# Low half of the gated values on POOL, preparations of batches 0 and 1 moved ahead, third score banks, kept units

### What does this kernel compute?

```python
# layer 0
h = x * (scale[:, None, :] * rsqrt(mean(x*x) + EPS)); val, gate = split(h @ up_w.T, 2)
h = val * gelu(gate); x = act_quant(h) @ weight_quant(down_w).T + x
# layer 1: weights of each batch from a hypernetwork
x = x + relu(x @ Wd_b.T + bd) @ Wu_b.T + bu
# layer 2
x = ((x - mean) * rsqrt(var + EPS) * weight + bias + tar_bias) * weight + bias
# layer 3: 16 heads of 32
a = gamma * rmsnorm(x) + beta; q, k, v = a @ W_q.T, a @ W_k.T, a @ W_v.T
x = x + a_alpha * ((softmax(scale * q @ k.T) @ v) @ W_o.T)
f = gamma2 * rmsnorm(x) + beta2
x = x + f_alpha * (silu(f @ gate_w.T) * (f @ hidden_w.T) @ out_w.T + out_b)
```

### What was edited?

1. The preparation of batch 0 runs in the last batch of `layer0`, spread over its j steps (`first_prep`, on PE, ACT, DVE; sums on POOL). `x_next` is handed over to the second block as `sq`.
2. The head of `layers123` starts with the fp16 halves of that value, by feature chunk, and q. Steps 0 to 5 of the preparation of batch 1 stand among the projections (`HEAD`); the rest of it is at earlier slots of step 0.
3. Up to the end of step 0 each order of scores takes turns in three banks; the third ones are the two of the FFN.
4. `g_low` goes from DVE to POOL; `product` then waits for `g_lo_done` where it waited for `g_hi_done`.
5. In step 7, 4 of 24 FFN units of batch 6 are kept for its boundary.
6. The loops over batches 1 to 6 are written out. In `layer0`, squares, sums and norm of batch 1 come earlier in batch 0.

```diff
+NORM_FIRST, NORM_REST = (5, 7), (11, 13)
 # layer0
-        x_next = sb("x_next", [P, C, S])
+        x_next = t["x_next"]
+                def first_prep(j):                      # on PE, called for each j of batch 7
+                    if j == 3:
+                        for c in range(C):
+                            mm = nc.tensor.matmul(ps_hy[:, 0, :], first_wbs[:, c * P:(c + 1) * P], x_next[:, c, :],
+                                                  start=(c == 0), stop=(c == C - 1))
+                    if j in (4, 5):
+                        for c in (2 * j - 8, 2 * j - 7):
+                            nc.tensor.matmul(ps_hy[:, 1 - c % 2, :], first_wbs[:, D + c * P:D + (c + 1) * P], rstd[:], ...)
+                    if j == 7:
+                        nc.tensor.matmul(ps_hy[:, 1, :], t["ones"][:], sumsq[:], start=True, stop=True)
+                    if j in (10, 14):
+                        for i in range(4):
+                            mm = nc.tensor.matmul(ps_hy[:, 0, i:i + 1], sumsq[:, i * P:(i + 1) * P], t["ones"][:, 0:1], ...)
+                    if j in (11, 15):
+                        for i in range(4):
+                            mm = nc.tensor.matmul(ps_hy[:, 1, i * P:(i + 1) * P],
+                                                  inv0_col[:, i:i + 1].broadcast_to((P, P)), t["ident"][:], ...)
...
                 for g in range(4):
                     quantise(NB - 1, g)
+                first_scale(1)
                 for c in range(C):
                     y_chunk(NB - 1, c, ps_u[:, c, :])
 # layers123
+ALONE_PREP_AT = [None] * (MEAN_STEP + 1) + [3, 6, 16, 19]
+ALONE_HIGH_AT = 26
+HEAD = [("q", (0, 1, 2, 3)), ("prep", (0,)), ("k", (0, 1)), ("prep", (1, 2)), ("k", (2, 3)), ("prep", (3, 4)),
+        ("v", (0, 1)), ("prep", (5,)), ("v", (2, 3))]
+HELD = 4
-def ffn_end(tau):
-    return FFN_FIRST + (FFN_MM - FFN_FIRST) * (tau + 1) // (2 * NSLOT)
+def ffn_end(tau, last=False):
+    end = FFN_MM - (HELD * UNIT_MM if last else 0)
+    return FFN_FIRST + (end - FFN_FIRST) * (tau + 1) // (2 * NSLOT)
-        sq = sb("sq", [P, C, S])
+        sq = t["x_next"]
+        banks = {"s": [ps_s[:, 0, :], ps_s[:, 1, :], ps_f[:, 0, :]], "t": [ps_t[:, 0, :], ps_t[:, 1, :], ps_f[:, 1, :]]}
 # POOL
+                def g_low(n, tau, last=False):
+                    for e in events_in(tau - 2, last):
+                        if event_kind(e)[0] == "hidden":
+                            j = event_kind(e)[1]
+                            pool.wait_ge(g_hi_done, NJ * n + j + 1)
+                            nc.gpsimd.tensor_tensor(g_lo[:, j % 8, :], g[:, j % 2, :], g_hi[:, j % 8, :], ALU.subtract)\
+                                .then_inc(g_lo_done, 1)
 # PE
+                def last_boundary(b):
+                    def held(k):
+                        ffn(b, b - 1, k * UNIT_MM, (k + 1) * UNIT_MM)
+                    held(20)
+                    turn(b, GROUPS - 1, True)
+                    held(21)
+                    for key in ("turn_hi", "turn_lo"):
+                        wait_emptied(pe, b, (key, GROUPS - 1))
+                    project(b, "o", LAST_O, True)
+                    held(22)
+                    sum_squares(b)
+                    held(23)
                 pe.wait_ge(presets, 2)
-                for k in range(PREP_STEPS):
-                    prep(None, 0, k)
-                pe.wait_ge(a_done, 1)
-                for i, name in enumerate("qkv"):
-                    project(None, name, 2 * i)
+                for name, groups in HEAD:
+                    if name == "prep":
+                        for k in groups:
+                            prep(0, 1, k)
+                    else:
+                        project(None, name, 2 * "qkv".index(name), groups=groups)
 # ACT
+                for c in range(C):
+                    first_high(c)
 # DVE
                     if j >= 2:
-                        dve.wait_ge(g_hi_done, NJ * n + j - 1)
+                        dve.wait_ge(g_lo_done, NJ * n + j - 1)
-                def g_low(n, j):
-                    dve.wait_ge(g_hi_done, NJ * n + j + 1)
-                    nc.vector.tensor_tensor(g_lo[:, j % 8, :], g[:, j % 2, :], g_hi[:, j % 8, :], ALU.subtract)\
-                        .then_inc(g_lo_done, 1)
...
-                with dve.Fori(1, NB - 1) as b:
+                for b in range(1, NB - 1):
                     step(b, False)
                     boundary(b, False)
```

More of the change, by code:

```diff
@@ L593, in batch @@
                                 chunk_high(g)
-                        if j == 11 and not last:
+                            if last:
+                                first_prep(j)
+                        if j == norm_at(b)[0] and not last:
                             squares(b + 1)
-                        if j == 13 and not last:
+                        if j == norm_at(b)[1] and not last:
                             root(b + 1)
@@ L686, in hyper_out, with first_scale @@
                                             AX.X, ALU.add).then_inc(hy_copied, 1)
+                def first_scale(k):
+                    dve.wait_ge(first_mm, FIRST_SUM[1] + 1 + 2 * k)
+                    if k == 1:
+                        dve.wait_ge(first_stored, 16)
+                    for c in range(C):
+                        weight = t["w2"][:, c:c + 1] if k == 0 else t["cn"][:, CN_AG, c, 0:1]
+                        nc.vector.scalar_tensor_tensor(out=x_next[:, c, :], in0=x_next[:, c, :], scalar=weight,
+                                                       in1=ps_hy[:, 1, :], op0=ALU.mult, op1=ALU.mult)\
+                            .then_inc(first_read, 1)
@@ L801, in batch @@
                             track_max(b, MAX_GROUPS.index(j) - 1)
-                        if j == 11 and not last:
+                        if j == norm_at(b)[0] and not last:
                             add_squares(b + 1)
-                        if j == 13 and not first and not last:
+                        if j == norm_at(b)[1] and not last:
                             normalise(b + 1)
@@ L850 @@
 FFN_FIRST = 24
+HELD = 4
+LAST_O = 22
 EVENTS = 40
@@ L889, with events_in @@
 EVENT_ENDS = event_ends()
-def events_in(tau):
+def events_in(tau, last=False):
     if tau < -1 or tau >= 2 * NSLOT:
         return []
-    first = 0 if tau == -1 else ffn_end(tau - 1)
-    return [e for e in range(EVENTS) if first < EVENT_ENDS[e] <= ffn_end(tau)]
+    first = 0 if tau == -1 else ffn_end(tau - 1, last)
+    return [e for e in range(EVENTS) if first < EVENT_ENDS[e] <= ffn_end(tau, last)]
 def event_kind(e):
@@ L910, with prep_at, sum_at, square_at @@
 OUT_EVENT = {event_kind(e)[1:]: e for e in range(EVENTS) if event_kind(e)[0] == "out"}
-def bank_uses(last):
-    s, t = [], []
+def prep_at(b):
+    return ALONE_PREP_AT if b == 0 else PREP_AT
+def sum_at(b):
+    return ALONE_SUM_AT if b == 0 else SUM_AT
+def square_at(b):
+    return ALONE_SQUARE_AT if b == 0 else SQUARE_AT
+def high_at(b):
+    return ALONE_HIGH_AT if b == 0 else HIGH_AT
+def row_slot(b, gp):
+    return 16 * gp + (18 if b == 0 else 16)
+def step_order(b):
+    order = []
+    last = b == NB - 1
@@ L916, in bank_uses @@
     for slot in range(NSLOT):
         if slot < TILES:
-            s.append(("s", slot))
+            order.append(("s", ("s", slot)))
         if T_LAG <= slot < T_LAG + TILES:
[L920 to L924, removed]
+            order.append(("t", ("t", slot - T_LAG)))
+        for gp in range(GROUPS):
+            if slot == row_slot(b, gp):
+                order.append(("s", ("row", gp)))
@@ L925, in bank_uses, with boundary_order @@
+        if slot in prep_at(b) and not last:
+            order.append(("s", ("prep", prep_at(b).index(slot))))
         for gp in range(GROUPS - 1):
             if slot == turn_slot(gp):
-                s += [("turn_hi", gp), ("turn_lo", gp)]
-    for i in ("turn", "o") if last else ("k", "turn", "o", "q", "v"):
+                order += [("s", ("turn_hi", gp)), ("s", ("turn_lo", gp))]
+    return order
+def boundary_order(b):
+    order = []
+    for i in ("turn", "o") if b == NB - 1 else ("k", "turn", "o", "q", "v"):
@@ L929, in bank_uses @@
         if i == "turn":
-            s += [("turn_hi", GROUPS - 1), ("turn_lo", GROUPS - 1)]
+            order += [("s", ("turn_hi", GROUPS - 1)), ("s", ("turn_lo", GROUPS - 1))]
         else:
[L932 to L940, removed]
@@ L943, with ring_uses @@
[L943 to L948, removed]
+            order += [("s" if g < 2 else "t", (i, g)) for g in range(4)]
+    return order
+def ring_uses():
+    head = [("s" if i == "prep" or g < 2 else "t", (i, g)) for i, gs in HEAD for g in gs]
+    parts = [(None, head, 3)]
+    for b in range(NB):
+        parts += [(b, step_order(b), 3 if b == 0 else 2), (b, boundary_order(b), 2)]
+    table, latest, count = {}, {"s": -1, "t": -1}, {(r, k): 0 for r in "st" for k in range(3)}
+    for b, order, banks in parts:
+        for ring, key in order:
```

(100 more changed lines are left out.)

430 lines of the change are left out of this document (278 added, 152 removed).

### Where does the old version spend its time?

How to read it: one execution, slowest core, us unless ns; L and a number is a source line. 1 busy time by engine, 2 the same in 40 slices (tenths; PEclk the granted TensorE clock), 3 DMA queues, 4 the chain that set the end, 5 groups by cost and what they waited for, 6 DMA issues and landing times. The chain is left out here.

```text
span 3016.7 us, 46898 instructions
## 1 busy us (share of the span) xinstructions
PE 2753.9 (91%) x17909; PEld 1344.7 (45%) x17938; DVE 1901.4 (63%) x2575; ACT 1335.8 (44%) x1804; POOL 670.4 (22%) x323
## 2 busy tenths in 40 slices
PE   8799999999984566999999999999999999999989
PEld 4344454454432223444444444444444544444434
DVE  4778778778764255567467477467476566656542
ACT  3333333333321147267357447436536626626621
POOL 0400000000000046044035125215305404504400
PEclk9999999999997766999999999999999999999999
DMA  5544444445662400522622532442342262252222
GB/s 189 182 144 168 148 136 164 154 133 187 232 178 91 132 15 1 154 78 64 169 75 73 145 101 71 121 131 71 104 144 69 85 168 71 71 161 71 85 77 91
DMA packets 181618, 354.68 MB, mean 118 GB/s; under 512 B 46592, under 2 KB 104064, under 8 KB 175104
## 3 DMA queue, kind: packets, MB, share of 16 engines
q1 hardware_dynamic: 181376, 351.41, 37.4%
HBM read 280.05 MB, written 54.53 MB: 111 GB/s over the span
## 5 line engine op out<-in xcount | busy, mean ns | idle before, releaser
L1280 POOL TENSOR_TENSOR split_p<-prob,split_p 128x1024 f16<-128x1024 f32 x256 | 548.4, 2145 | 645.9 <-ACT split_p L1549 645.5
L1379 PE MATMUL ps_f<-f_hi,wring 128*128 128x512 f16 x2048 | 667.7, 382 | 17.4 <-DVE f_lo L1841 10.5
L1757 DVE TENSOR_REDUCE q_max<-ps_s 128x1 f32<-128x512 f32 x512 | 348.8, 685 | 114.0 <-PE ps_s L1387 112.2
L1540 ACT ACTIVATE prob<-ps_t 128x512 f32<-128x512 f32 x512 | 299.4, 592 | 266.0 <-PE ps_t L1403 235.9
L446 PE MATMUL ps_u<-h_hi,up_hi 128*128 128x512 f16 x1024 | 389.7, 381 | 25.6 <-DVE h_lo L635 21.2
L1379 PE MATMUL ps_f<-f_lo,wring 128*128 128x512 f16 x1024 | 391.3, 382 | 0.0
L448 PE MATMUL ps_u<-h_hi,up_lo 128*128 128x512 f16 x1024 | 389.8, 381 | 0.0
L447 PE MATMUL ps_u<-h_lo,up_hi 128*128 128x512 f16 x1024 | 389.7, 381 | 0.0
L1379 PEld LDWEIGHTS ps_f<-f_hi,wring 128*128 128x128 f16 x2048 | 200.4, 98 | 266.1 <-issue 27.9
L1379 PE MATMUL ps_f<-g_hi,wring 128*128 128x512 f16 x1024 | 311.3, 378 | 0.0
L581 ACT ACTIVATE gelu<-ps_u 128x512 f32<-128x512 f32 x128 | 76.2, 596 | 483.1 <-PE ps_u L448 483.0
(11 more groups left out here) (212 smaller groups left out, 4384.1 us busy)
## 6 DMA issues: line engine op xcount, KB each, us to landing
ring<-in_hyper SPq DMA_DIRECT2D x128, 512.0 KB, 4.3
wring<-split_gh SPq DMA_DIRECT2D x128, 512.0 KB, 3.3
wring<-split_attn SPq DMA_DIRECT2D x64, 512.0 KB, 4.3
wring<-split_out SPq DMA_DIRECT2D x64, 512.0 KB, 3.8
qs<-split_p SPq DMA_DIRECT2D x96, 128.0 KB, 4.4
ks<-split_p SPq DMA_DIRECT2D x96, 128.0 KB, 4.9
x_next<-in_x SPq DMA_DIRECT2D x8, 1024.0 KB, 6.9
ring<-in_up SPq DMA_DIRECT2D x16, 512.0 KB, 4.5
```

What stands on the lines that cost most here:

```text
L1280: nc.gpsimd.tensor_tensor(p_lo[:, h % 2, two, :], prob[:, two, :], p_hi[:, h % 2, two, :], ALU.subtract).then_inc(p_lo_done, 1)
L1379: mm = nc.tensor.matmul(ps_f[:, bank, :], lo if term == 2 else hi, r_lo if term == 1 else r_hi, start=(q == 0), stop=(q == count - 1))
L1540: nc.scalar.activation(prob[:, kb, :], ps, ACT.Exp, scale=SCORE_SCALE)\
L1757: nc.vector.tensor_reduce(q_max[:, gp % 2, qb, r:r + 1], ps, AX.X, ALU.max)\
```

### How fast was the old version?

| | |
|---|---|
| time, median of 3 runs | 3016.38 us (3014.59 to 3022.22) |
| profiled execution, its own time / its span | 3018.7 us / 3016.7 us |
| PE busy | 2753.9 us (91%) |
| DVE / ACT / POOL busy | 1901.4 / 1335.8 / 670.4 us |
| layer 0, 80 to 900 us | PE 778.32 of 820 us, granted clock 0.99 |
| 900 to 940 us | PE 29.74 of 40 us, clock 0.83 |
| 940 to 980 us | PE 11.52 of 40 us, clock 0.66 |
| 980 to 1010 us | PE 9.04 of 30 us, clock 0.50 |
| 1010 to 1060 us (projections, waiting for the stacks) | PE 37.66 of 50 us, clock 0.81 |
| 1060 to 1120 us (step 0) | PE 38.95 of 60 us, clock 0.67 |
| 1180 to 1230 us (end of step 0, boundary) | PE 40.65 of 50 us, clock 0.71 |
| 2860 to 2880 us (end of step 7) | PE 13.04 of 20 us |
| POOL's low half of the probabilities, 128x1024 | 256 times, 2145 ns each |

### Did it help?

New time over old: 0.9616, so faster.

| | before | changed |
|---|---|---|
| median | 3019.24 us (3014.59 to 3022.22, 4 runs) | 2903.01 us (2900.71 to 2904.47, 4 runs) |
| ratio, 95% interval | | 0.9616 [0.9599, 0.9633] |
| profiled span, mean granted clock | 3016.7 us, 0.958 | 2898.8 us, 0.978 |
| DVE busy / POOL busy | 1901.4 / 670.4 us | 1761.3 / 828.1 us |

A forecast was written before the change was run, and what follows sets the result against it. Where the change acts, chains of small operations, not PE, were taken as the limit. The terms -55 + 10 + 10 - 30 - 12 - 11 = -88 us, rounded down for clock lost in the head, gave 2932 us, range 2895 to 2975.

The forecast's parts named there:

- Head: Before the first projection: with the preparation done earlier, projections start near 954 us instead of 1008.85, 55 us less.
- Given back in layer 0: Layer 0, where PE is busy 95%: the same preparation matmuls now lie there and cost 10 us, small operations included.
- Given back in the projections: Projections: steps 0 to 5 of the next preparation, eighteen passes, 12 us at the head's clock, taken as 10 us more.
- Step 0: Step 0: preparation steps and their waits leave, three banks per order; turnaround sets the pace; 30 us less of about 150.
- Fed steps 1 to 6: Fed steps: DVE loses 1240 ns 128 times but isn't full; 12 us less, written-out loops included; at most 56 us available.
- FFN units kept for the end of step 7: End of step 7: kept units fill time in which PE idles at a reduced clock, 11 us less.
- The strongest way to a slower time: POOL, steps 1 to 7: queued low halves delay products, 78 us, plus 15 in layer 0's last batch: 3025 us; slower 0.03.

### Why was the prediction right, and which of its terms were off?

The forecast was 2932 us (2895 to 2975), from a sum of 88 us less; measured were 2903.01 us, 116 less. The main cause of the outcome is that PE no longer waits through serial chains around the head of the second block: from the last store of layer 0 to the sum of squares at step 0's boundary took 293.4 us before and 196.9 us after, 96.5 us less, of which layer 0 gave 8.5 back. That is 88.0 of the 118 us between the spans. Runs with parts put back confirm 31.8 us of total time for the spreading at the head and 24.1 us for step 0's moved preparation and third banks together; the rest of the 88 is read from traces.

All six terms of the sum missed to the same side, from 1.3 to 13.8 us each, so nothing cancelled.

- **Head: the chain of preparation steps ahead of the first projection goes, forecast 55 us less; 56.3 measured.** Right in mechanism and size. With batch 0's preparation run one step after another behind layer 0, the first projection came 55.0 us after the last store; spread over the last batch it comes 9.5 us after it, waiting for weights. Unforeseen was a second part: even unspread, the chain started 1.2 us after the last store at the end of the first block, against 13.0 us in the second block, where it stood behind the block's start and a transfer, and the projections began 13.1 us earlier than before.
- **Given back in layer 0, where that preparation now lies, forecast 10: 8.5** by the traces; the preparation itself costs some 10.8 us there, as the serial version ended layer 0 at 940.7 us and the changed one at 951.5. Net, spreading gained 31.8 us of total time.
- **Given back in the projections by the first steps of batch 1's preparation, forecast 10: 3.6.** The sum took 18 passes at the price of the head, 5.50 us for eight. There the granted clock was 0.53 in the first 4.0 us; the eight passes behind them took 4.01 us. Among the changed kernel's projections the clock was 0.96 and eight passes took 3.60 us. With the steps taken out again PE's busy time fell by 7.7 us (40.39 to 32.71) but the stretch by only 4.7: about 3 us of the passes filled time in which PE would have waited.
- **Step 0 (no FFN beside the scores), forecast 30 less: 43.8.** This term was mis-sized most. The forecast named the moved preparation and the banks and priced them together, on a step of about 150 us; with its boundary the step took 190.1. Undone alone in step 0 they are worth 22.6 and 10.1 us, both together 30.9, so they are what the forecast had in mind. Missing was a wait that it had not looked for: DVE stood 6.9 us for the raw adapter weights of batch 1, with the row maxima behind it, and PE 8.2 us behind those. By the trace that wait is gone; no run had it alone, and some 5 us stay open. The later place of the row step (the transposition of the row maxima) is worth nothing in the changed kernel: put back, it took 2900.99 us. What it is worth with two banks and the preparation in step 0 was not run; PE's wait for it fell from 10.6 to 0.5 us there while waits behind it grew.
- **Fed steps 1 to 6, forecast 12 less: 16.8, for another reason.** Here a step of the forecast failed: it listed DVE's relief of 1240 ns 128 times first and the loops as an extra. With the subtraction back on DVE the kernel took 2905.27 us, a ratio of 0.9614 against 0.9616. Writing out the loops alone made the kernel before 10.5 us shorter in this stretch, and its time 3007.29 us against 3020.78. That the number came near is luck. The other 6.3 us have no run that shows their cause: with the subtraction back the stretch was 3.4 us longer in one trace, which is within what single traces differ by.
- **FFN units kept for the end of step 7, forecast 11 less: 13.6** in step 7; without them 13.8 us come back in total time. Right.
- **The strongest way to a slower time**, products waiting for low halves in POOL's queue, did not happen: POOL had 705 us idle ahead of these operations in all, and moving them back to DVE did not make the kernel faster.

Why relieving DVE brought so little can be read in two places. First, DVE was not full: 896 of 1432 us. PE's listed waits in steps 1 to 6 summed to 64.6 us before and 61.1 after. Second, the mean of 1240 ns mixed work and waiting. Of the 128 subtractions on DVE 78 took about 0.69 us; the other 50 took 2.10 us in the mean, all 50 started while POOL was in an operation of 2.1 us, and all ended 0.54 to 0.55 us after it. The Trainium skill, SBUF — State Buffer, section "Who interferes with whom", says that a DVE instruction with two SBUF inputs contends with a GpSimd instruction that reads SBUF, and that the port pair they share is an exclusive lock. This subtraction has two SBUF inputs, and the 50 ends behind POOL's agree with it. On POOL the work then holds up others: DVE's on_lo subtraction rose from 921 to 1202 ns in the mean over 24 in steps 1 to 6, and neg_max's second half from 176 to 402 ns, with PE's wait for neg_max there going from 10.2 to 13.8 us. With the subtraction back on DVE the three were 943 ns, 175 ns and 8.3 us.

### What carries over to other kernels?

Look for gains where PE stands at a seam (block start, first and last batch, turn of a loop): the serial chain moved beside dense matmuls cost here about a quarter of what it cost alone (10.8 us against 55.0 - 9.5 = 45.5), and by total time not a third (45.5 - 31.8 = 13.7). Price a matmul that moves at the clock of the place where it goes, and take off the waits that it fills. And before an engine is relieved, read how the operation's times spread and what runs beside the long ones, not only its mean, and ask whether PE's waits end at it.

### What did the runs show of the hardware?

- When the 128x512 subtraction on DVE, which reads two SBUF tiles, started during one of POOL's 2.1 us operations, it ended 0.54 to 0.55 us after that operation, 50 times of 50 in the kernel before, and took 1.27 to 2.23 us instead of 0.69.
- Loops written for all engines cost 10.5 us over six passes. PE waited 1.9 us at most for its own issue and 2.4 us at most for DVE behind a turn; in straight code the same place took at most 0.8 us.
- A subtraction of 128x512 took 693 ns in the median on DVE and 1158 ns on POOL. The Trainium skill, GPSIMD Engine Reference, section "Elementwise — side-by-side cycle accounting", gives GpSimd about twice DVE's time for an addition of two fp32 tensors of 2048 elements; here, with 512 elements and an fp16 result, it is 1.67 times.
- TensorE's granted clock in step 0 was 0.76 with three banks, 0.68 with two, and 0.69 with three banks and the row step earlier, at 146.3, 156.4 and 148.1 us. Between the first and the last of these PE's busy time rose by 5.2 us (106.90 to 112.13) and the step by only 1.8: at the lower clock the matmuls also filled time in which PE waited, about a quarter of the step.
- In the ten microseconds ahead of the first projection PE was idle and the clock 0.50, the lower of its two levels (1.2 GHz). In the changed kernel the projections' matmuls then took 0.63 us each with their modelled ends until 963.5 us, 2.5 us after the first, and 0.38 us from there on; in the kernel before the same change came 5.1 us after the first.
